# Weight conversion tied to the steps of the first stage, four input buffers, and a row kept on four partitions

## The chip, the cores and the metric

The kernel runs on all 8 cores of one Trainium2 chip. Every core takes one sequence of the batch (2048 tokens of 2048 features) and all the weights; the cores exchange nothing. The time is device microseconds of the slowest core.

## The reference, cut to what matters

One block of a network: a gated recurrent mixer, then a mixture of 16 experts (4 of them used per token, by a router) and one shared expert. The inputs are float32, x of shape (8, 2048, 2048).

```python
# part 1: mixer
n = layernorm(x)
r, f, c = silu(n @ Wr), sigmoid(n @ Wf), silu(n @ Wc)
h[t] = f[t] * h[t-1] + (1 - f[t]) * c[t]       # an associative scan over the tokens
y = r * rmsnorm(h) * ln_scale @ Wo
x = x + layernorm(y)
# part 2: experts, for n = layernorm(x)
comb = the 4 largest sigmoid scores of the router, divided by their sum, else 0
routed = sum over e of comb[:, e] * ((silu(n @ Wg[e].T) * (n @ Wu[e].T)) @ Wd[e].T)
x = x + layernorm(routed + shared expert)
```

## The kernel before

Every operation goes through a small scheduler (`KBuild.op`): it gives each engine its instructions in the order in which the program is written, and adds waits on counting semaphores. A tile's last writer and its readers are kept in a `Res` object. A DMA waits, besides, for the one that last used its semaphore: 6 semaphores serve SyncE's queue (SP), 4 ScalarE's and 4 GpSimd's (POOL), so that at most 4 of POOL's DMAs are under way. Engines and queues run strictly in order. `barrier` makes every engine wait for all work so far, except for POOL's DMAs.

**Weight conversion.** The weights come as float32 and are used as bf16. `d2d` (line 281) copies them from one place in device memory to another, and the DMA converts on the way; POOL issues it. All of it is written at the very start: first f, c, r and o (each 8 pieces of 256 rows, 1 MB of bf16), then 17 experts, each with 4 pieces of wg, 4 of wu (1 MB each) and 2 of wd (2 MB each). In units of 1 MB that is 32 for the four square matrices and 12 for each expert, 236 in all.

**Stage A1** (`a1_tiles`, line 364; 16 tiles of 128 tokens, two at a time): SP loads two tiles of x (line 367) into two buffers, VectorE takes mean and variance (line 307), normalises to bf16 (line 338), TensorE transposes (line 383), ScalarE copies to `x_n1T`. The two buffers are free again when VectorE has normalised them. A barrier follows.

**Stage A2** (loop over M = 0 to 15, line 512; one M is 128 of the 2048 features): SP loads three panels of 512 KB, `pan_f`, `pan_c` and `pan_r`, each with one buffer (line 516), and they wait for the whole converted matrix. For g = 0 to 3 (512 tokens each) TensorE makes f, c and r with 16 matmuls each (line 530), ScalarE and VectorE apply the activations. Then `emit_sq(M-1)` (line 550) squares h of the M before, sums it over the 128 features by a matmul with ones (line 555) and adds the row to `sqacc`, one partition of 2048 numbers (line 566). Then `emit_scan(M)` runs the scan on VectorE, and line 579 multiplies its result into `p_bf`. After the loop `emit_sq(15)`, then 1/sqrt(mean + eps) on the one-partition row (lines 591, 595, 598), which goes to memory (line 601). A barrier follows.

**Stage A3** loads that row to all 128 partitions as `rstd_bc` (line 631) and then, for 4 slices of 512 tokens and M = 0 to 15, loads a 512 KB panel `pano` of the converted o matrix (line 639, two buffers), multiplies (line 648), and scales by `rstd_bc` (line 655, two PSUM buffers). Transposes, layernorm and the residual follow per slice. Then comes the router.

**Stage C** runs the 17 experts for two chunks of 1024 tokens. `load_T` (line 861) loads the converted weights in halves into two slots; the matmuls are at lines 928, 950 and 986.

Of the kernel before, what the change touches and what calls it, by code (L numbers as in the profile page):

```python
# [14 lines left out]
D = 2048  # L15
# [31 lines left out]
class KBuild:  # L47
# [20 lines left out]
    def barrier(self):  # L68
        targets = [(s, self.counts[s]) for s in self.sems
                   if self.counts[s] > 0 and not s.startswith("d_gpsimd")]  # L70
        for e in ENGINES:
# [126 lines left out]
def build_nc(debug=()):  # L198
# [39 lines left out]
    with ExitStack() as st:  # L238
# [42 lines left out]
        def d2d(dst, srcap, rows, piece):  # L281
            toks = []
            for a in range(0, rows, piece):
# [4 lines left out]
                    dma=True))  # L288
# [3 lines left out]
        t_wat = {w: d2d(wat_scr[w], wmap_in[w], D, 256) for w in "fcro"}  # L292
        t_wg, t_wu, t_wd = [], [], []
        for e in range(NE):
            t_wg.append(d2d(wg_scr[e * D:(e + 1) * D, :],
                            wg_in[e * D:(e + 1) * D, :], D, 512))
            t_wu.append(d2d(wu_scr[e * D:(e + 1) * D, :],
                            wu_in[e * D:(e + 1) * D, :], D, 512))
            t_wd.append(d2d(wd_scr[e * FF:(e + 1) * FF, :],
                            wd_in[e * FF:(e + 1) * FF, :], FF, 512))  # L300
# [53 lines left out]
        dump = sb("dump", [128, D], F32, scA1)  # L354
        xtile = [sb(f"xtile{i}", [128, D], F32, scA1) for i in range(2)]
        xn1t = [sb(f"xn1t{i}", [128, D], BF16, scA1) for i in range(2)]
        dump1 = sb("dump1", [128, D], F32, scA1)
        r_xtile = [Res(f"xtile{i}", fenceA) for i in range(2)]
        r_xn1t = [Res(f"xn1t{i}", fenceA) for i in range(2)]
        r_dump1 = Res("dump1", fenceA)  # L360
        dumps = [dump, dump1]
        r_dumps = [r_dump, r_dump1]

        def a1_tiles(tp):
            for i in range(2):
                tt = tp + i
                k.op("sync", lambda q, tt=tt, xb=xtile[i]: q.dma_start(
                    out=xb[:], in_=x_in[tt * 128:(tt + 1) * 128, :]),
                    writes=[r_xtile[i]], dma=True)
            for i in range(2):  # L370
                ln_pre(xtile[i], r_xtile[i], i)
            for i in range(2):
                ln_post(i)
            for i in range(2):
                ln_apply(xtile[i][:], r_xtile[i], xn1t[i][:], r_xn1t[i], i)
# [47 lines left out]
        r_pan = {w: Res(f"pan_{w}", fenceA) for w in "fcr"}  # L423
# [702 lines left out]
```

How the kernel before makes its waits and increments, by code:

```python
            def th2(engine, wl=wl):  # L74
                for sh, v in wl:
                    engine.wait_ge(sh, v)
# [67 lines left out]
        def thunk(engine, wl=wait_list, fn=fn, ih=inc_handle, ia=inc_amt):  # L144
            for sh, v in wl:
                engine.wait_ge(sh, v)
            last = fn(engine)
            assert last is not None, "op fn must return last instruction"
            last.then_inc(ih, ia)
# [22 lines left out]
            def fthunk(engine, wl=wl):  # L172
                for sh, v in wl:
                    engine.wait_ge(sh, v)
# [6 lines left out]
                def qthunk(engine, pend=pend):  # L181
                    for sh, v in pend:
                        engine.wait_ge(sh, v)
```

## Time and profile before

| what | value |
|---|---|
| five runs | 9389.62, 9389.65, 9779.55, 10422.53, 10479.74 us |
| median of the five | 9779.55 us |
| profiled execution | 9406.65 us |
| its span (core 4, the slowest) | 9405.1 us; the 8 cores 9372.4 to 9405.1 us |
| A1, until the first panel load | 0 to 709 us |
| A2, until the row is stored | 709 to 2733 us |
| A3 and router | 2733 to about 3487 us |
| expert stage with its ends | about 3487 to 9405 us |
| granted TensorE clock, mean of the span | 0.902 (core 4) |

The profiled execution lies 17 us (0.18%) above the two lowest of the five runs. Times below are of core 4, in microseconds from the start of its span. A row of the timeline reads: start, duration, engine, line, operation, result<-source, size, count, and in brackets how long the engine sat idle before it and what it then waited for. SPq and POOL rows of `DMA_DIRECT2D` are the issue of a DMA, not its transfer.

### The profile page before, as it was taken

Reading aid. Unit: us, or ns where it says so; the run is one execution under the profiler, and the core shown is the slowest. Engines: PE = TensorE matmul, PEld = TensorE weight load, DVE = VectorE, ACT = ScalarE, POOL = GpSimd, SP = SyncE. Lnnn points to the kernel's source line nnn. Section 1 sums busy time; section 2 is a strip of 40 time slices with the busy share of each in tenths; the row PEclk is TensorE's granted clock in tenths of the full one; section 3 lists DMA queues with packets and bytes.
Section 4 is the critical chain, followed back from the end, with each engine's and each line's share of the span. In section 5 each row is a group of like instructions: output and inputs, shape, how many; then the busy total and the mean of one; then the engine's idle time right before and its main releaser. Section 6 shows DMA issues by size and latency. Waiting matters only on the chain.

```text
span 9405.1 us, 82722 instructions; the slowest of 8 cores (9372.4 to 9405.1 us)
## 1 busy us (share of the span) xinstructions
PE 6930.0 (74%) x30876; PEld 3118.1 (33%) x31488; DVE 2533.0 (27%) x4601; ACT 638.1 (7%) x1038; POOL 100.7 (1%) x206
## 2 busy tenths in 40 slices
PE   0002443344654539999999999996999999999997
PEld 0001111111222214444444444443444444444443
DVE  0111322331444322223222232223223232232223
ACT  0000000000101100000000000001000000000001
POOL 0000000000000000000000000000000000000000
PEclk9997676666777769999999999998999999999997
DMA  9999999999213332222222222214222222222222
GB/s 120 126 127 118 115 116 117 117 116 115 48 50 130 129 112 74 77 91 74 77 74 79 90 74 77 74 63 154 77 74 74 87 82 77 74 74 89 79 74 90
DMA packets 266995, 866.63 MB, mean 92 GB/s; under 512 B 43729, under 2 KB 52049, under 8 KB 248657
## 3 DMA queue, kind: packets, MB, share of 16 engines
q0 software_dynamic: 10784, 247.48, 23.7%
q1 hardware_dynamic: 167154, 399.91, 13.1%
q10 hardware_dynamic: 88672, 213.92, 6.0%
q8 instruction: 266, 4.36, 0.2%
q14 instruction: 119, 0.97, 0.0%
HBM read 1066.64 MB, written 289.55 MB: 144 GB/s over the span
## 4 chain that ended last, share of the span: by engine, by line
PE 69%; DMA 12%; another core or an unknown queue 10%; DVE 5%; issue 2%; ACT 1%; DVEq 0%; SPq 0%; ACTq 0%
PE ps L928 20%; PE ps L950 20%; PE ps L986 20%; PE ps L530 6%; DMA pan_f<-wf_scr 5%; DMA xtile<-x_in 3%; PE ps L648 2%; DVE bnb L307 2%; DMA pano<-wo_scr 1%; DMA x1r<-x_scr 1%; DMA slot<-wg_scr 1%; PE ps_sq L555 0%; PE ps_bf L710 0%; DVE u L962 0%
## 5 line engine op out<-in xcount | busy, mean ns | idle before, releaser
L928 PE MATMUL ps<-xs,slot 128*128 128x512 bf16 x8530 | 1879.7, 380 | 109.2 <-DMA slot<-wg_scr 100.2
L986 PE MATMUL ps<-a_bf,slot 128*128 128x512 bf16 x8528 | 1886.2, 381 | 70.2 <-DVE a_bf L967 58.3
L950 PE MATMUL ps<-xs,slot 128*128 128x512 bf16 x8530 | 1886.5, 381 | 9.3
L928 PEld LDWEIGHTS ps<-xs,slot 128*128 128x128 bf16 x8704 | 852.7, 98 | 1130.5 <-issue 108.7
L986 PEld LDWEIGHTS ps<-a_bf,slot 128*128 128x128 bf16 x8704 | 852.0, 98 | 1104.4 <-issue 115.3
L950 PEld LDWEIGHTS ps<-xs,slot 128*128 128x128 bf16 x8704 | 854.5, 98 | 1036.1 <-issue 39.4
L962 DVE TENSOR_TENSOR u<-ps,comb_bc 128x512 f32<-128x512 f32 x512 | 354.1, 692 | 2885.9 <-PE ps L950 2885.9
L1003 DVE TENSOR_TENSOR y_acc<-y_acc,ps 128x512 f32<-128x512 f32 x1024 | 704.2, 688 | 1113.4 <-PE ps L986 1113.4
L938 ACT ACTIVATE silu_g<-ps 128x512 bf16<-128x512 f32 x544 | 324.8, 597 | 5146.4 <-PE ps L928 5146.3
L383 PE MATMUL ps_bf<-idb,xn1t 128*128 128x128 bf16 x256 | 32.4, 305 | 675.1 <-DVE xn1t L338 644.7
L530 PE MATMUL ps<-x_n1T,pan_c 128*128 128x512 bf16 x1024 | 259.4, 412 | 353.4 <-DMA pan_c<-wc_scr 353.4
L530 PE MATMUL ps<-x_n1T,pan_f 128*128 128x512 bf16 x960 | 263.3, 422 | 327.7 <-DMA pan_f<-wf_scr 292.5
L530 PE MATMUL ps<-x_n1T,pan_r 128*128 128x512 bf16 x1024 | 253.3, 404 | 338.6 <-DMA pan_r<-wr_scr 338.6
L967 DVE TENSOR_TENSOR a_bf<-u,silu_g 128x512 bf16<-128x512 f32 x512 | 354.6, 693 | 57.1 <-DVE u L962 7.7
L540 DVE TENSOR_SCALAR f<-f 128x512 f32<-128x512 f32 x64 | 27.2, 425 | 1040.6 <-ACT f L537 1040.6
L648 PE MATMUL ps<-p_bf,pano 128*128 128x512 bf16 x1000 | 234.3, 389 | 75.2 <-DMA pano<-wo_scr 68.8
L530 PEld LDWEIGHTS ps<-x_n1T,pan_c 128*128 128x128 bf16 x1024 | 105.9, 104 | 498.6 <-issue 397.2
L530 PEld LDWEIGHTS ps<-x_n1T,pan_f 128*128 128x128 bf16 x1024 | 107.3, 106 | 493.9 <-issue 398.6
L530 PEld LDWEIGHTS ps<-x_n1T,pan_r 128*128 128x128 bf16 x1024 | 104.5, 103 | 479.1 <-issue 374.0
L383 PEld LDWEIGHTS ps_bf<-idb,xn1t 128*128 128x128 bf16 x256 | 24.7, 137 | 682.4 <-issue 682.4
L307 DVE BATCH_NORM_STATS2 bnb<-xtile 128x6 f32<-128x512 f32 x64 | 44.4, 694 | 618.9 <-DMA xtile<-x_in 613.2
L555 PE MATMUL ps_sq<-Hbuf,ones 128*1 128x512 f32 x128 | 104.0, 909 | 131.6 <-ACT Hbuf L551 84.4
(98 smaller groups left out, 1883.9 us busy)
## 6 DMA issues: line engine op xcount, KB each, us to landing
wg_scr<-wg_in POOLq DMA_DIRECT2D x68, 1024.0 KB, 51.6
wu_scr<-wu_in POOLq DMA_DIRECT2D x68, 1024.0 KB, 40.4
wd_scr<-wd_in POOLq DMA_DIRECT2D x34, 2048.0 KB, 54.9
slot<-wg_scr ACTq DMA_DIRECT2D x34, 2048.0 KB, 15.0
slot<-wg_scr SPq DMA_DIRECT2D x34, 2048.0 KB, 13.9
slot<-wu_scr ACTq DMA_DIRECT2D x34, 2048.0 KB, 16.2
slot<-wu_scr SPq DMA_DIRECT2D x34, 2048.0 KB, 14.0
slot<-wd_scr SPq DMA_DIRECT2D x34, 2048.0 KB, 12.4
```

The costliest lines, as they stand in the source:

```text
L307: k.op("vector", lambda v, j=j, bnb=bnb, xt=xt: v.bn_stats(out=bnb[:, j, :], in_=xt[:, j * 512:(j + 1) * 512]), reads=[r_xt], writes=[r_bnb])
L383: last = t.transpose(out=ps_bf[:, j * 128:(j + 1) * 128], in_=x1t[:, kt * 128:(kt + 1) * 128], identity=idb[:])
L530: last = t.matmul(out=pp[:], lhsT=pan[wn][:, kt * 128:(kt + 1) * 128], rhs=x_n1T[:, kt, g * 512:(g + 1) * 512], start=(kt == 0), stop=(kt ...
L555: k.op("tensor", lambda t, j=j: t.matmul(out=ps_sq[0:1, :], lhsT=ones[:], rhs=Hbuf[:, j * 512:(j + 1) * 512], start=True, stop=True), read ...
L648: last = t.matmul(out=ps[pb][:], lhsT=pano[M % 2][:, kt * 128:(kt + 1) * 128], rhs=p_bf[:, kt, sl * 512:(sl + 1) * 512], start=(kt == 0), ...
L928: last = t.matmul(out=ps[pi][:], lhsT=slot[si_g][:, kt * FF + ft * 128: kt * FF + (ft + 1) * 128], rhs=xs[:, kt, sl2 * 512:(sl2 + 1) * 512 ...
L938: s.activation(out=silu_g[:, ft, sl2 * 512:(sl2 + 1) * 512], in_=ps[pi][:], func=AF.Silu),
L950: last = t.matmul(out=ps[pi][:], lhsT=slot[si_u][:, kt * FF + ft * 128: kt * FF + (ft + 1) * 128], rhs=xs[:, kt, sl2 * 512:(sl2 + 1) * 512 ...
L962: v.tensor_tensor(out=u512[:], in0=ps[pi][:], in1=comb_bc[:, ssl2], op=OP.mult),
L967: v.tensor_tensor(out=a_bf[:, ft, ssl2], in0=u512[:], in1=silu_g[:, ft, ssl2], op=OP.mult),
L986: last = t.matmul(out=ps[pi][:], lhsT=slot[si_d][:, fk * D + ht * 128: fk * D + (ht + 1) * 128], rhs=a_bf[:, fk, sl2 * 512:(sl2 + 1) * 512 ...
L1003: v.tensor_tensor(out=y_acc[:, ht, ssl2], in0=y_acc[:, ht, ssl2], in1=ps[pi][:], op=OP.add),
```

## The change

It has four parts, and a small one at the end.

1. The conversion of f, c, r and o stays at the start. That of expert e is written in iteration M = e of A2 (e below 16), and its pieces wait for the first r matmuls of that iteration (`[mmt]`, g = 0). Expert 16's is written after `emit_sq(15)` and waits for TensorE to be that far. The 4 semaphores of POOL's queue stay.
2. `xtile` gets four buffers in the place of two, and the loads of a pair are issued before the pair ahead of it is worked on. Two unused tiles go.
3. `pan_r` gets two buffers; `pan_f` and `pan_c` keep one. Loads of panels, of `pano` and of the experts wait for the pieces that they read, no longer for the whole matrix.
4. The row of sums is kept as four pieces of 512 numbers on partitions 0, 32, 64 and on a tile `sqacc3` of its own. It is stored raw, by four DMAs, each of which waits for the one before (all write `row_scr`). Scale, square root and reciprocal are done after the broadcast load, on the 128 x 2048 tile `rstd_bc`.

```diff
@@ d2d and the experts' conversion
-        def d2d(dst, srcap, rows, piece):
+        def d2d(dst, srcap, rows, piece, deps=()):
...
-                    dma=True))
+                    dma=True, extra_deps=deps))
...
-        t_wat = {w: d2d(wat_scr[w], wmap_in[w], D, 256) for w in "fcro"}
-        t_wg, t_wu, t_wd = [], [], []
-        for e in range(NE):
-            t_wg.append(d2d(wg_scr[e * D:(e + 1) * D, :],
...
+        t_wat = {w: d2d(wat_scr[w], wmap_in[w], D, 256) for w in "fcr"}
+        t_wat["o"] = d2d(wat_scr["o"], wmap_in["o"], D, 256)
...
+        def emit_expert_d2d(e, deps):
+            t_wg[e] = d2d(wg_scr[e * D:(e + 1) * D, :],
+                          wg_in[e * D:(e + 1) * D, :], D, 512, deps)
...
@@ A1
+        xtile = [sb(f"xtile{i}", [128, D], F32, scA1) for i in range(4)]
...
+                if tp + 2 + i < 16:
+                    a1_load(tp + 2 + i)
...
+        a1_load(0)
+        a1_load(1)
         for tp in range(0, 16, 2):
             a1_tiles(tp)
@@ A2
-                    extra_deps=t_wat[wn], writes=[r_pan[wn]], dma=True)
+                    extra_deps=[t_wat[wn][M // 2]], writes=[r_pan[wn][mpw]],
+                    dma=True)
...
+                if g == 0 and M < NE:
+                    emit_expert_d2d(M, [mmt])
...
         emit_sq(KT - 1)
-
-        k.op("vector", lambda v: v.tensor_scalar(
-            out=sqacc[0:1, :], in0=sqacc[0:1, :], scalar1=1.0 / D,
...
+        emit_expert_d2d(16, [k.barrier_token_tensor()])
...
+        for j in range(4):
+            srcx = sqacc3[0:1, :] if j == 3 else sqacc[j * 32:j * 32 + 1, :]
+            k.op("sync", lambda q, j=j, srcx=srcx: q.dma_start(
+                out=row_scr[0:1, j * 512:(j + 1) * 512], in_=srcx),
+                reads=[r_sqacc3 if j == 3 else r_sqacc],
+                writes=[r_rowscr], dma=True)
@@ A3
+        k.op("vector", lambda v: v.tensor_scalar(
+            out=rstd_bc[:], in0=rstd_bc[:], scalar1=1.0 / D, scalar2=EPS,
+            op0=OP.mult, op1=OP.add), reads=[r_rbc], writes=[r_rbc])
+        k.op("scalar", lambda s: s.activation(
+            out=rstd_bc[:], in_=rstd_bc[:], func=AF.Sqrt),
+            reads=[r_rbc], writes=[r_rbc])
+        k.op("vector", lambda v: v.reciprocal(rstd_bc[:], rstd_bc[:]),
+             reads=[r_rbc], writes=[r_rbc])
```

POOL's queue, from the last pieces of o to expert 0 (wg_scr is the copy of its gate weights), before:

```order
L287 DMA wo_scr<-wo 32x16384 [waits d_gpsimd3]
L287 DMA wg_scr<-wg_in 32x16384 [waits d_gpsimd0]
L287 DMA wg_scr<-wg_in 32x16384 [waits d_gpsimd1]
L287 DMA wg_scr<-wg_in 32x16384 [waits d_gpsimd2]
L287 DMA wg_scr<-wg_in 32x16384 [waits d_gpsimd3]
L287 DMA wu_scr<-wu_in 32x16384 [waits d_gpsimd0]
```

The same place now, down to expert 1; d_gpsimd waits are for an earlier DMA of the same queue, c_tensor is for TensorE:

```order
L291 DMA wo_scr<-wo 32x16384 [waits d_gpsimd3]
L291 DMA wg_scr<-wg_in 32x16384 [waits c_tensor,c_vector,c_scalar,d_sync0,d_sync1,d_sync2,d_sync3,d_sync4,d_sync5,d_gpsimd0]
L291 DMA wg_scr<-wg_in 32x16384 [waits d_gpsimd1]
L291 DMA wg_scr<-wg_in 32x16384 [waits d_gpsimd2]
L291 DMA wg_scr<-wg_in 32x16384 [waits d_gpsimd3]
L291 DMA wu_scr<-wu_in 32x16384 [waits d_gpsimd0]
...
L291 DMA wd_scr<-wd_in 64x16384 [waits d_gpsimd1]
L291 DMA wg_scr<-wg_in 32x16384 [waits c_tensor,d_gpsimd2]
```

The order of the copies is the same; the first piece of each expert now waits for TensorE (and expert 0's for the end of A1), and the rest follow it.

SP's queue in A2, two iterations (the panels), before:

```order
L516 DMA pan_f<-wf_scr 128x2048 [waits d_sync3,c_tensor]
L516 DMA pan_c<-wc_scr 128x2048 [waits c_tensor]
L516 DMA pan_r<-wr_scr 128x2048 [waits c_tensor]
L516 DMA pan_f<-wf_scr 128x2048 [waits d_sync0,c_tensor]
L516 DMA pan_c<-wc_scr 128x2048 [waits c_tensor]
L516 DMA pan_r<-wr_scr 128x2048 [waits c_tensor]
```

And now:

```order
L531 DMA pan_f<-wf_scr 128x2048 [waits d_sync3,c_tensor]
L531 DMA pan_c<-wc_scr 128x2048 [waits c_tensor]
L531 DMA pan_r<-wr_scr 128x2048
L531 DMA pan_f<-wf_scr 128x2048 [waits d_sync0,c_tensor]
L531 DMA pan_c<-wc_scr 128x2048 [waits c_tensor]
L531 DMA pan_r<-wr_scr 128x2048 [waits d_gpsimd1]
```

`pan_r` no longer waits for TensorE, and stands where it stood, behind `pan_c`.

SP's queue from the end of A2 into A3 (row_scr is the stored row), before and then now:

```order
L601 DMA row_scr<-sqacc 1x2048 [waits c_vector]
L631 DMA rstd_bc<-row_scr 128x2048 [waits c_tensor,c_vector,c_scalar,d_sync0,d_sync1,d_sync2,d_sync3,d_sync4,d_sync5]
L639 DMA pano<-wo_scr 128x2048 [waits d_gpsimd0,d_gpsimd1,d_gpsimd2,d_gpsimd3]
L639 DMA pano<-wo_scr 128x2048
L639 DMA pano<-wo_scr 128x2048 [waits d_sync5,c_tensor]
```

The second piece, of the changed program:

```order
L616 DMA row_scr<-sqacc 1x512 [waits c_vector]
L616 DMA row_scr<-sqacc 1x512 [waits d_sync3]
L616 DMA row_scr<-sqacc 1x512 [waits d_sync4]
L616 DMA row_scr<-sqacc 1x512 [waits c_vector,d_sync5]
L648 DMA rstd_bc<-row_scr 128x2048 [waits c_tensor,c_vector,c_scalar,d_sync0,d_sync1,d_sync2,d_sync3,d_sync4,d_sync5]
L664 DMA pano<-wo_scr 128x2048 [waits d_gpsimd0]
L664 DMA pano<-wo_scr 128x2048
L664 DMA pano<-wo_scr 128x2048 [waits d_sync2,c_tensor,d_gpsimd1]
```

One store became four in a chain, each waiting for the DMA semaphore of the one before.

## Rows read from the trace of the kernel before

**Rows 1.** The page, the span in 40 slices of 235 us.

```profile
DMA  9999999999213332222222222214222222222222
```

**Rows 2.** Stretches: us, busy us by engine (instructions), granted clock, DMA share, GB/s.

```profile
73.00:338.00 265.00, 12.14 (x96) 9.28 (x96) 28.70 (x54) 14.64 (x19) 12.28 (x25) 1.00 1.00 127
709.00:2326.00 1617.00, 629.09 (x2305) 241.45 (x2354) 400.01 (x1110) 103.44 (x152) 66.78 (x134) 0.69 1.00 116
```

**Rows 3.** DMA queues, 709 to 2326 us, SP's: packets, MB, share.

```profile
q1 hardware_dynamic: 5184, 18.88, 5.3%
```

**Rows 4.** Tiles pan_f, pan_c, pan_r, 709 to 2326 us: 12 loads each, issue to landing.

```profile
DMA to landing us min/median/max: 36.6/38.2/42.2
DMA to landing us min/median/max: 63.9/67.9/73.1
DMA to landing us min/median/max: 94.0/98.3/101.7
```

**Rows 5.** Timeline of one iteration of A2, SP's issues, VectorE's last add, TensorE's first r.

```profile
1107.86 0.32 SPq L516 DMA_DIRECT2D pan_f<-wf_scr  x1
...
1127.08 0.68 DVE L566 TENSOR_TENSOR sqacc<-sqacc,ps_sq 1x512 f32<-1x512 f32 x1 [2.19 <-PE ps_sq L555]
...
1216.56 6.00 PE L530 MATMUL ps<-x_n1T,pan_r 128*128 128x512 bf16 x16 [30.68 <-DMA pan_r<-wr_scr]
...
1246.82 0.32 SPq L516 DMA_DIRECT2D pan_f<-wf_scr  x1
```

**Rows 6.** Timeline, SP: first panel loads of iterations 0, 12, 13, 14.

```profile
709.19 0.33 SPq L516 DMA_DIRECT2D pan_f<-wf_scr  x1
...
2326.10 0.32 SPq L516 DMA_DIRECT2D pan_f<-wf_scr  x1
...
2439.05 0.32 SPq L516 DMA_DIRECT2D pan_f<-wf_scr  x1
...
2506.68 0.32 SPq L516 DMA_DIRECT2D pan_f<-wf_scr  x1
```

**Rows 7.** Timeline, POOL's issues: the start, the last of o's waits, wd of experts 4 and 15.

```profile
1.53 2.09 POOL L287 DMA_DIRECT2D wf_scr<-wf  x4 [0.84 <-POOLq L199]
15.45 0.49 POOL L287 DMA_DIRECT2D wf_scr<-wf  x1 [11.83 <-DMA wf_scr<-wf]
...
338.56 0.49 POOL L287 DMA_DIRECT2D wg_scr<-wg_in  x1 [10.35 <-DMA wo_scr<-wo]
...
886.31 0.54 POOL L287 DMA_DIRECT2D wd_scr<-wd_in  x1 [9.84 <-DMA wu_scr<-wu_in]
...
2222.07 0.50 POOL L287 DMA_DIRECT2D wd_scr<-wd_in  x1 [11.15 <-DMA wu_scr<-wu_in]
```

**Rows 8.** Timeline, VectorE's statistics in A1: tiles 0 and 1.

```profile
110.60 3.08 DVE L307 BATCH_NORM_STATS2 bnb<-xtile 128x6 f32<-128x512 f32 x4 [110.60 <-DMA xtile<-x_in]
142.27 3.09 DVE L307 BATCH_NORM_STATS2 bnb<-xtile 128x6 f32<-128x512 f32 x4 [27.96 <-DMA xtile<-x_in]
```

**Rows 9.** Timeline, end of A2: last adds of M = 14 and 15, store, broadcast load.

```profile
2660.33 0.68 DVE L566 TENSOR_TENSOR sqacc<-sqacc,ps_sq 1x512 f32<-1x512 f32 x1 [2.13 <-PE ps_sq L555]
...
2714.76 0.68 DVE L566 TENSOR_TENSOR sqacc<-sqacc,ps_sq 1x512 f32<-1x512 f32 x1 [2.19 <-PE ps_sq L555]
...
2733.15 0.28 SPq L601 DMA_DIRECT2D row_scr<-sqacc  x1
2734.67 0.34 SPq L631 DMA_DIRECT2D rstd_bc<-row_scr  x1
```

**Rows 10.** The DMA view, issues: KB each, median us to landing; then SP's wait.

```profile
pano<-wo_scr SPq DMA_DIRECT2D x64, 512.0 KB, 3.6
xrt<-x_in SPq DMA_DIRECT2D x16, 1024.0 KB, 8.2
...
SPq L146 <- DMA rb_sb<-rb_in: 8.9, 1, 8.9
```

**Rows 11.** Timeline, VectorE in A3: the scaling of M = 3 in the first slice.

```profile
2760.36 0.69 DVE L655 TENSOR_TENSOR y2s<-ps,rstd_bc 128x512 f32<-128x512 f32 x1 [2.76 <-PE ps L648]
```

More of the change, by code:

```diff
@@ L81, in barrier, with barrier_token_tensor @@
                     know[s] = v
+    def barrier_token_tensor(self):
+        sem = "c_tensor"
+        return Token(sem, self.counts[sem], {sem: self.counts[sem]})
     def fence(self):
@@ L353, in build_nc, with a1_load @@
         scA1 = st.enter_context(ExitStack())
-        dump = sb("dump", [128, D], F32, scA1)
-        xtile = [sb(f"xtile{i}", [128, D], F32, scA1) for i in range(2)]
+        xtile = [sb(f"xtile{i}", [128, D], F32, scA1) for i in range(4)]
         xn1t = [sb(f"xn1t{i}", [128, D], BF16, scA1) for i in range(2)]
-        dump1 = sb("dump1", [128, D], F32, scA1)
-        r_xtile = [Res(f"xtile{i}", fenceA) for i in range(2)]
+        r_xtile = [Res(f"xtile{i}", fenceA) for i in range(4)]
         r_xn1t = [Res(f"xn1t{i}", fenceA) for i in range(2)]
-        r_dump1 = Res("dump1", fenceA)
-        dumps = [dump, dump1]
-        r_dumps = [r_dump, r_dump1]
+        def a1_load(tt):
+            b4 = tt % 4
+            k.op("sync", lambda q, tt=tt, xb=xtile[b4]: q.dma_start(
+                out=xb[:], in_=x_in[tt * 128:(tt + 1) * 128, :]),
+                writes=[r_xtile[b4]], dma=True)
         def a1_tiles(tp):
             for i in range(2):
[L366 to L369, printed above, removed]
+                if tp + 2 + i < 16:
+                    a1_load(tp + 2 + i)
             for i in range(2):
-                ln_pre(xtile[i], r_xtile[i], i)
+                b4 = (tp + i) % 4
+                ln_pre(xtile[b4], r_xtile[b4], i)
             for i in range(2):
@@ L412, in build_nc @@
         tmpA = sb("tmpA", [128, 512], F32, scA2)
-        sqacc = sb("sqacc", [1, S], F32, scA2)
-        pan = {w: sb(f"pan_{w}", [128, KT * 128], BF16, scA2)
-               for w in "fcr"}
+        sqacc = sb("sqacc", [128, 512], F32, scA2)
+        sqacc3 = sb("sqacc3", [1, 512], F32, scA2)
+        pan = {w: [sb(f"pan_{w}{i}", [128, KT * 128], BF16, scA2)
+                   for i in range(2 if w == "r" else 1)] for w in "fcr"}
         r_f0b = [Res(f"f0_{i}", fenceA) for i in range(2)]
@@ L422, in build_nc @@
         r_sqacc = Res("sqacc", fenceA)
-        r_pan = {w: Res(f"pan_{w}", fenceA) for w in "fcr"}
+        r_sqacc3 = Res("sqacc3", fenceA)
+        r_pan = {w: [Res(f"pan_{w}{i}", fenceA)
+                     for i in range(2 if w == "r" else 1)] for w in "fcr"}
         def emit_scan(M, f0, c0, r_f0, r_c0):
@@ L560, in emit_sq @@
                     if Mprev == 0:
[L561 to L570 removed]
+                        k.op("vector", lambda v, dst=dst: v.tensor_copy(
+                            out=dst, in_=ps_sq[0:1, :]),
+                            reads=[r_pssq], writes=[rdst])
+                    else:
+                        k.op("vector", lambda v, dst=dst: v.tensor_tensor(
+                            out=dst, in0=dst, in1=ps_sq[0:1, :], op=OP.add),
+                            reads=[r_pssq, rdst], writes=[rdst])
             if M > 0:
@@ L874, in load_T @@
                              [:, half * 8:(half + 1) * 8, :]),
-                         extra_deps=t_w, writes=[r_slot[si][half]], dma=True)
+                         extra_deps=t_w[half * 2:half * 2 + 2],
+                         writes=[r_slot[si][half]], dma=True)
             else:
@@ L886, in load_T @@
                              [:, half * 4:(half + 1) * 4, :]),
-                         extra_deps=t_w, writes=[r_slot[si][half]], dma=True)
+                         extra_deps=t_w[half:half + 1],
+                         writes=[r_slot[si][half]], dma=True)
             return si
```

52 lines of the change are left out of this document (22 added, 30 removed).

## The prediction

> **What bounds the kernel now.** I read the 40 slices first. The DMA line stands at 9 for the first ten slices, until about 2350 us, and at 1 to 4 almost everywhere after [rows 1]. From about 3487 us TensorE works at full clock, and the change leaves that part alone but for narrower waits on copies that are long done there. So the question is the first 2800 us.
>
> The stretches say who fills the DMA engines. In A1 VectorE is busy 28.7 of 265 us and TensorE 12, with a DMA share of 1.00; in A2 up to 2326 us the share is 1.00 again, with TensorE busy 629 of 1617 us at a mean granted clock of 0.69 [rows 2]. SP's own loads take 5.3% of the engines [rows 3]; the rest is POOL's weight conversion, one 1 MB unit after another at some 10 us.
>
> Next the loads that wait behind it. The three panels of one iteration are issued within 7 us and land 38, 68 and 98 us after their issues [rows 4]: one after another, about 33 us each. A panel of the same 512 KB lands in 3.6 us in A3, where POOL is silent [rows 10]. Iterations 0 to 11 of A2 take (2326.1 - 709.2) / 12 = 134.7 us each; the one from 2439.1 to 2506.7, with no conversion beside it, takes 67.6 [rows 6]. In A1 a tile of x lands about every 35 us (110.6, then 142.3 within a pair) [rows 8]. So the conversion sets the pace of A1 and of A2 until about 2400 us, though nobody needs the experts' weights before 3400.
>
> **A1.** Only the 32 units of f, c, r and o stay at the start. The wait that ended at 338.6 us is for the last piece of o [rows 7]; with x streaming without a break, I take 346 us. The first tile lands at 110.6, as before. One more each 34 us (between the 31.7 of the row and the 37 of a first load) puts tile 7 at about 348 us. From there nothing is in the way: two tiles of x in A3 land in 8.2 us [rows 10], and VectorE needs 28.7 / 3 = 9.6 us for a pair, since 54 instructions are three pairs [rows 2]; with gaps, 12. Five pairs and some 6 us of transposes and copies give 348 + 60 + 6 = 414 us for the end of A1, against 709. The last panel has to come and three groups of matmuls run, at the low clock about 6 us each [rows 5]: the first r matmuls of M = 0 end at about 432. I call that moment T(0); T(M) is the same in iteration M. The bounds are 420 and 460.
>
> **A2.** POOL may start expert M at T(M). What one iteration then costs is the smaller of two times. First, the panels. T is 1216.56 + 6.00 = 1222.6 in the row, and the next `pan_f` is issued 24.2 us later [rows 5]. `pan_r` is issued 6.9 us behind it and lands 98.3 us after that, if copies run all the time: T + 129.4 [rows 4]. With 6 us for the matmuls that is the measured 134.7, within a microsecond. Second, the end of the copies. Experts followed each other at (2222.07 - 886.31) / 11 = 121.4 us [rows 7]. A fresh start costs more: the first unit of the kernel ended 13.9 us after its issue (1.53 to 15.45) where later ones take some 10 [rows 7], so 4 us. Copies end at T + 0.6 + 4 + 121.4 + 0.7 = T + 126.7. There most of `pan_r` is in, and what is left comes fast: T + 127. With 6 us of matmuls an iteration takes 133 us, almost what it took. T(15) = 432 + 15 x 133 = 2427.
>
> The bounds: upwards 134.7, since an iteration never waits for the copies themselves. Downwards, copies that start in bursts and run at 9.2 us a unit (issue gaps of 8.7 plus half a microsecond occur) give 110 + 1 + 6, about 118.
>
> The scan does not bind. In the undisturbed iteration the chain of scan, activations and squares takes 67.6 us [rows 6]; it fits under the waits for panels.
>
> **The second buffer of `pan_r`** I cost at nothing. Its load is still issued behind that of `pan_c`, which waits for TensorE, so it leaves SP 3 us earlier at most, and then stands behind two panels on the same engines. The Trainium skill ("Trainium Kernel Development and Optimization", Best Practices) says to double-buffer so that transfers overlap compute. By that rule the third panel wait would go; by the rows above, 98 us from issue to landing with the other two ahead, it stays. The rule's outcome is a rival below.
>
> **From A2 into A3.** After T the old iteration reached the last add of its squares at 1127.8, with T at 1107.86 - 24.2 = 1083.7: T + 44 [rows 5]. From the last add of M = 14 to that of M = 15 it was 2715.4 - 2661.0 = 54.4 us [rows 9], nearly all of it scan. So the row of sums is complete at T(15) + 98. Before, 17.7 us of scaling, root and reciprocal followed until the store at 2733.15, and 1.5 us later SP issued the broadcast load [rows 9]. The 17.7 us go from here. In their place stand four stores in a chain, and the copies of experts 15 and 16 run beside them: POOL is busy until T(15) + 126.7 + 121 = T(15) + 248. A tiny load at the start, beside the copies, cost 8.9 us [rows 10]. I take 4 x 8.9 = 36 us; the bounds are 6 us (four times 1.5) and 60. "DMA: Bandwidth & Descriptors" of the Trainium skill (Anatomy of one DMA) gives about 2 us of fixed cost for a small DMA; by that figure the chain would be an estimated 8 us and the forecast unchanged within 10, since the copies last longer. The store alone took 1.5 us, near the page; the 8.9 us were measured beside copies, and they decide here.
>
> Then T(15) + 134: the broadcast load, 1 MB in 128 rows like a tile of x, 36 us, to T + 170. The first `pano` behind it takes 33 us (T + 203), the second another 33 (T + 236), the third is freed when the copies end (T + 249). The new scaling, root and reciprocal on 128 x 2048 need about as long as on one partition (17 us, as VectorE and ScalarE work on all partitions at once) and lie beside the wait for the first `pano`. If that cover were gone they would cost up to 17 us. M = 3 of A3 is scaled at T(15) + 259.6, and from there the cadence is the old one. Before, that was at 2760.4 [rows 11].
>
> **The sum.** 432 + 1995 + 259.6 = 2686.6 in place of 2760.4: 74 us less. In parts: T(0) was at about 709 + 2 + 98 + 6 = 815 [rows 4, 6], so the start comes 383 us earlier. From there to the complete row it took 2715 - 815 = 1900 us, with the last three to four iterations undisturbed; now none is, and it takes 1995 + 98 = 2093: 193 us back. From the row to M = 3 of A3 it took 45 us and takes 161.6: 117 back. 9406.65 - 74 = 9333 for the profiled execution. The two lowest of the five runs lie 17 us under the profiled one, and it is this level that I forecast, not the median of 9779.55, which takes in higher runs of the same kernel. 9333 - 17 = 9316 us, or 0.8% under 9389.6.
>
> **The rivals.**
>
> *The double buffer works.* `pan_r` waits for nothing and hides. An iteration is 134.7 less 31 us, 104; copies are then the slower ones, and pile up until 432 + 17 x 121.4, about 2496 us. A3, begun at 1992 + 134 = 2126, has by then had `pano` panels at 33 us each and done some ten. Before, ten were done at about 2760.4 + 7 x 4 = 2788. That gives 290 us less, about 9100. Against it speak the landings of 98 us [rows 4] and SP's order.
>
> *The copies run faster in bursts.* All cores pause and start near T, and the rate is bound by something that recovers. At 124 us an iteration, 15 x 9 = 135 us more are won: about 9181. The first units ran at 9.6 us, against 10.1 in A2 [rows 7]; SP's 5.3% explains that difference [rows 3], so little speaks for it.
>
> *The gain is given back whole.* An iteration stays at 134.7 and A1 ends late (T(0) = 460): T(15) = 2480, and 20 us less than before remain: about 9369. The change moves the copies out of A1 and does not shrink them, so this is near.
>
> *Slower: copies spill into A3.* POOL's copies slow down when each expert must start afresh and SP's queue is never empty. At 144 us an expert they end at 432 + 17 x 144 = 2880, while the iterations stay at 134.7 and A3 begins at 2452 + 134 = 2586. Its panels come at 33 us each until 2880, 8 of them, where M = 8 was done at about 2780 before. That is about 105 us slower, 9495. It turns to a loss from some 138 us an expert (11.5 us a unit): then the copies end at 2780 and A3 has done five. Units in A1 took 10.5 us beside x; in A2 none was that slow on average [rows 7].
>
> **How the numbers follow.** Forecast, 9316, 0.72; double buffer, 9100, 0.03; faster copies, 9181, 0.08; given back, 9369, 0.12; spill, 9495, 0.05. The likeliest alone spans 9270 to 9355. For 8 in 10 the range must take in "given back" and most of the unknown in the iteration (133 down to about 126, 15 times, is 105 us): 9210 to 9390. About 2% is what a measurement of this kernel can tell from no change. Faster by more than that is under 9202: three quarters of the faster copies, the double buffer, a little of the forecast's tail, 0.10. Slower by more than that is over 9577, the worse half of the spill, 0.03. The rest, 0.87, is within 2%.
>
> **What would show it.** Right: the first panel load near 414 us; iterations near 133 us, with the waits for all three panels still there; POOL's last issue about 2650; the DMA line at 9 except for one slice around 400 us; the first `pano` about 200 us after T(15). Wrong: iterations under 120 us or over 136; waits for `pan_r` gone; copies that last into the second slice of A3; expert stages that differ from before.

## The result, and the profile after

The changed kernel was faster by 2.8%: 9120.36 us at its lowest, where the kernel before had 9386.11. The ratio is 0.9717, with a 95% interval of 0.9689 to 0.9745. I had forecast 9316 us, 0.8% faster, and a range that ended at 9210; the result lies 90 us below the range. (The medians, 9699.51 us of 6 runs and 9776.68 of 10, take in executions in which some cores ran at a lower granted clock, and ratios and times below are of the other executions or, where a kernel had none, of its other cores.)

The profiled execution took 9120.36 us with a span of 9118.8 on core 1; the eight cores lie between 9076.9 and 9118.8. Rows of the changed kernel are of core 1 where no other is named; those of the kernel before are of core 4. Of the slices of its page only the first third differs from before:

```profile
PE   0233444444155389999999999978999999999997
...
DMA  9799999999933232222222222223222222222222
```

Where DMA stood at 9 for ten slices [rows 1], it now has one 7 (the pause at the end of A1) and nine more slices of 9. Up to there I was right. The expert stage is unchanged: on core 0 it starts with the load of `xs` at 3454.48 before and at 3182.20 now, and lasts 5925 and 5927 us to the end of the span. All of the gain lies ahead of it.

SP's issues give the steps (timeline, columns as in [rows 6]):

```profile
402.63 0.33 SPq L531 DMA_DIRECT2D pan_f<-wf_scr  x1
...
442.60 0.32 SPq L531 DMA_DIRECT2D pan_f<-wf_scr  x1
...
1431.83 0.32 SPq L531 DMA_DIRECT2D pan_f<-wf_scr  x1
1435.28 0.32 SPq L531 DMA_DIRECT2D pan_c<-wc_scr  x1
1435.64 0.75 SPq L531 DMA_DIRECT2D pan_r<-wr_scr  x1
1554.03 0.32 SPq L531 DMA_DIRECT2D pan_f<-wf_scr  x1
...
2346.42 33.70 SPq L616 DMA_DIRECT2D row_scr<-sqacc  x4
2389.95 0.35 SPq L648 DMA_DIRECT2D rstd_bc<-row_scr  x1
```

A1 ends at 402.6 in place of 709.2, as I had worked out (414). `pan_r` now leaves 0.4 us behind `pan_c`, so the second buffer does what it says. But the iteration between the two `pan_f` of the middle takes 122.2 us; I had said 133, against 134.7 before.

Its waits for panels, with the last one of the iteration ahead, in TensorE's timeline:

```profile
1401.91 5.66 PE L548 MATMUL ps<-x_n1T,pan_r 128*128 128x512 bf16 x16 [18.55 <-DMA pan_r<-wr_scr]
...
1468.21 4.95 PE L548 MATMUL ps<-x_n1T,pan_f 128*128 128x512 bf16 x16 [17.63 <-DMA pan_f<-wf_scr]
...
1498.10 5.35 PE L548 MATMUL ps<-x_n1T,pan_c 128*128 128x512 bf16 x16 [24.95 <-DMA pan_c<-wc_scr]
...
1523.45 6.33 PE L548 MATMUL ps<-x_n1T,pan_r 128*128 128x512 bf16 x16 [19.99 <-DMA pan_r<-wr_scr]
```

The same waits for `pan_f` and `pan_c` before; that for `pan_r` was 30.68 us [rows 5]:

```profile
1145.46 3.57 PE L530 MATMUL ps<-x_n1T,pan_f 128*128 128x512 bf16 x8 [18.56 <-DMA pan_f<-wf_scr]
...
1180.73 5.15 PE L530 MATMUL ps<-x_n1T,pan_c 128*128 128x512 bf16 x16 [29.55 <-DMA pan_c<-wc_scr]
```

All three waits are still there, shorter by 1, 5 and 11 us: the later the panel, the more. T is 1401.91 + 5.66 = 1407.6, and `pan_r`, the last, lands at T + 115.9 where I had T + 127. POOL's issues of the same iteration:

```profile
1408.15 1.96 POOL L291 DMA_DIRECT2D wg_scr<-wg_in  x4 [55.27 <-PE ps L548]
1421.94 0.49 POOL L291 DMA_DIRECT2D wu_scr<-wu_in  x1 [11.84 <-DMA wg_scr<-wg_in]
...
1463.50 0.51 POOL L291 DMA_DIRECT2D wd_scr<-wd_in  x1 [11.38 <-DMA wu_scr<-wu_in]
1472.86 0.50 POOL L291 DMA_DIRECT2D wd_scr<-wd_in  x1 [8.86 <-DMA wu_scr<-wu_in]
1530.35 1.96 POOL L291 DMA_DIRECT2D wg_scr<-wg_in  x4 [56.98 <-PE ps L548]
```

The copies start 0.6 us after T and run at some 10 us a unit while both cores of a pair copy (more on that below). Over the whole stage the tiles' landings say the same: `pan_c` 62.3 us and `pan_r` 87.4 after their issues (medians), where [rows 4] had 67.9 and 98.3.

The head of A3, in VectorE's and TensorE's timeline:

```profile
2428.21 1.23 DVE L651 TENSOR_SCALAR rstd_bc<-rstd_bc 128x2048 f32<-128x2048 f32 x1 [79.07 <-DMA rstd_bc<-row_scr]
...
2432.82 12.95 DVE L657 RECIPROCAL rstd_bc<-rstd_bc 128x2048 f32<-128x2048 f32 x1 [3.38 <-ACT rstd_bc L654]
...
2458.40 6.47 PE L674 MATMUL ps<-p_bf,pano 128*128 128x512 bf16 x16 [110.04 <-DMA pano<-wo_scr]
...
2497.71 0.69 DVE L681 TENSOR_TENSOR y2s<-ps,rstd_bc 128x512 f32<-128x512 f32 x1 [3.49 <-PE ps L674]
```

The last row is M = 3 of A3; it stood at 2760.36 [rows 11]. That is 262.7 us earlier, where I had 74. The new scaling, root and reciprocal take 17.6 us, lie inside the wait for the first `pano`, and cost nothing. In POOL's timeline the last copy is now issued 81 us later than before. First the kernel before, then the one after, with its first expert ahead:

```profile
2353.02 0.51 POOL L287 DMA_DIRECT2D wd_scr<-wd_in  x1 [9.29 <-DMA wu_scr<-wu_in]
```

```profile
418.91 1.94 POOL L291 DMA_DIRECT2D wg_scr<-wg_in  x4 [117.66 <-PE ps L548]
...
2433.75 0.51 POOL L291 DMA_DIRECT2D wd_scr<-wd_in  x1 [10.15 <-DMA wu_scr<-wu_in]
```

I had this issue at about 2650. The copies of o end at about 342 (q0 moves nothing in the window 340 to 350), and expert 0 starts at 418.9: some 77 of the 81 us are this one pause, which all cores make together. The pauses between experts in A2, for which I had charged about 12 us each, cost the copies next to nothing. This is most of the miss. What remains to be done once the copies are over is what shrank: 3450.2 - 2353.0 = 1097 us before, 3190.5 - 2433.8 = 757 after, up to the load of `xs` (3450.2 and 3190.5).

### The profile page after: what moved, and what is told of

It reads as the page before. It is cut to its first block, busy times and chain, and to the rows that moved or that the text cites. A ratio compares the mean times of both kernels' runs of the same rounds, so it can differ in the third digit from the quotient of the medians.

```text
span 9118.8 us, 83157 instructions; the slowest of 8 cores (9076.9 to 9118.8 us)
## 1 busy us (share of the span) xinstructions
PE 6945.3 (76%) x31488; PEld 3114.0 (34%) x31488; DVE 2531.5 (28%) x4601; ACT 639.3 (7%) x1038; POOL 100.4 (1%) x206
## 4 chain that ended last, share of the span: by engine, by line
PE 73%; another core or an unknown queue 11%; DMA 9%; DVE 4%; issue 2%; ACT 1%; DVEq 0%; SPq 0%; ACTq 0%
PE ps L1014 21%; PE ps L956 21%; PE ps L978 21%; PE ps L548 7%; DMA pan_f<-wf_scr 6%; PE ps L674 2%; DVE bnb L315 2%; DMA pano<-wo_scr 1%; DMA slot<-wg_scr 1%; DMA x1r<-x_scr 1%; DMA xtile<-x_in 0%; PE ps_bf L736 0%; DMA ones<-ones_f 0%; ACT xn2st L744 0%
## 5 line engine op out<-in xcount | busy, mean ns | idle before, releaser
L548 PE MATMUL ps<-x_n1T,pan_c 128*128 128x512 bf16 x1024 | 264.3, 417 | 371.3 <-DMA pan_c<-wc_scr 371.3
L548 PE MATMUL ps<-x_n1T,pan_r 128*128 128x512 bf16 x1024 | 264.8, 418 | 307.8 <-DMA pan_r<-wr_scr 307.8
L548 PE MATMUL ps<-x_n1T,pan_f 128*128 128x512 bf16 x1024 | 263.4, 416 | 271.8 <-DMA pan_f<-wf_scr 271.8
L674 PEld LDWEIGHTS ps<-p_bf,pano 128*128 128x128 bf16 x1024 | 99.3, 100 | 316.5 <-issue 213.2
L736 PE MATMUL ps_bf<-idb,xn2b 128*128 128x128 bf16 x256 | 32.4, 305 | 211.3 <-DVE xn2b L346 180.4
```

Source lines behind the costliest of these rows:

```text
L548: last = t.matmul(out=pp[:], lhsT=pan[wn][mpw][:, kt * 128:(kt + 1) * 128], rhs=x_n1T[:, kt, g * 512:(g + 1) * 512], start=(kt == 0), stop ...
L674: last = t.matmul(out=ps[pb][:], lhsT=pano[M % 2][:, kt * 128:(kt + 1) * 128], rhs=p_bf[:, kt, sl * 512:(sl + 1) * 512], start=(kt == 0), ...
```

## The experiments

The first question was why copies that pause lose no time: because a neighbour core uses what the paused one leaves, or because a core's own copies run faster after a pause, or because of the second buffer. Later ones were what each part is worth, and what sets the waits for panels. Each text names its theories. All times are of the slowest core. The runs came in three groups on different chips; the kernel before took 9381.64 us in the first, 9335.33 to 9337.68 in the second and 9337.53 to 9339.29 in the third.

**One core alone, and one pair.** The kernel before, on core 0 and, with ids = [0, 1], on cores 0 and 1. Only sequence 0 (sequences 0 and 1) is computed, and the host repeats it; a core's own work is the same.

```diff
-    in_maps = [_in_map(inputs, b, shared) for b in range(NCORES)]
-    res = run_bass_kernel_spmd(nc, in_maps, core_ids=list(range(NCORES)))
+    ids = [0]
+    in_maps = [_in_map(inputs, b, shared) for b in ids]
+    res = run_bass_kernel_spmd(nc, in_maps, core_ids=ids)
```

> The kernel before, run on core 0 alone (the other seven cores do nothing; the output holds sequence 0 only). Theory N (memory shared with a neighbour sets the pace of the copies): with the neighbour silent a unit of 1 MB, 10.1 us before, takes at most 7 us, the copies end by about 1650 us instead of 2400, and the three panels of an iteration land well under 38, 68 and 98 us after their issues. Theory B (the pace is the core's own DMA engines, and a burst is faster by itself): a unit still takes 9.6 to 10.1 us and the copies end near 2400 us; iterations of A2 stay near 134 us.

> The kernel before on cores 0 and 1 only. Theory N with the pair as the unit that shares: a unit takes 10 us as with eight cores, iterations 134 us. If the memory of the whole chip is what is shared, two cores alone get the pace of one core alone (7 us or less). Theory B: 10 us, as with one core.

One core: 8373.86 us. Its copies run at double pace; POOL's timeline at the start of the kernel:

```profile
15.22 0.49 POOL L287 DMA_DIRECT2D wf_scr<-wf  x1 [4.50 <-DMA wf_scr<-wf]
20.69 0.49 POOL L287 DMA_DIRECT2D wf_scr<-wf  x1 [4.98 <-DMA wf_scr<-wf]
25.64 0.49 POOL L287 DMA_DIRECT2D wf_scr<-wf  x1 [4.46 <-DMA wf_scr<-wf]
30.49 0.49 POOL L287 DMA_DIRECT2D wc_scr<-wc  x1 [4.35 <-DMA wf_scr<-wf]
35.35 0.49 POOL L287 DMA_DIRECT2D wc_scr<-wc  x1 [4.37 <-DMA wf_scr<-wf]
```

Four units in 35.35 - 15.22 = 20.1 us are 5.03 us each, where eight cores took 10.0 for the same four and 10.1 in A2. And yet the DMA engines read as busy in both cases. The slices of the page of this run, then those of the pair's:

```profile
DMA  9999980023331222122212221322222212221222
GB/s 233 236 227 224 226 195 25 22 90 127 129 126 67 79 83 86 65 82 83 86 64 83 83 83 63 146 81 83 72 75 86 83 69 77 86 83 67 79 83 101
```

```profile
DMA  9999999999213332222222222214222222222222
GB/s 120 127 127 117 116 116 118 116 116 116 48 52 126 127 118 75 75 80 90 77 75 75 77 90 79 75 54 146 86 83 75 77 75 82 87 75 77 75 78 104
```

A DMA share of 9 stands beside 230 GB/s with one core and beside 118 with two: the share tells that packets are in the engines, not how fast they go. The pair took 9373.68 us and all eight cores 9381.64, so nothing beyond the pair is shared that matters here: the limit is something that cores 0 and 1 have in common. `pan_r` lands 46.3 us after its issue alone, 96.5 in the pair. The Trainium skill ("HBM Reference", Specifications (TRN2)) says that two cores share one memory's bandwidth, and tells us to time a DMA-bound change with both at work; the two runs agree. I call it the pair's memory below, by that page: the runs show that the pair shares the limit, not which part of the chip it is.

**The pair in the changed kernel.** With this the trace of the changed kernel can be read again, on two neighbours. The q0 rows of the DMA view in two windows of 10 us give what each core's copies did. Core 2 in 1394 to 1404, then core 3 in the same window:

```profile
q0 software_dynamic: 11, 0.00, 0.1%
```

```profile
q0 software_dynamic: 96, 2.10, 103.4%
```

Core 3 wrote 2.10 MB while core 2 stood still, against 1.05 in the 10 us before. POOL's timeline of core 3 shows the same:

```profile
1383.51 1.96 POOL L291 DMA_DIRECT2D wg_scr<-wg_in  x4 [66.00 <-PE ps L548]
1396.89 0.49 POOL L291 DMA_DIRECT2D wu_scr<-wu_in  x1 [11.42 <-DMA wg_scr<-wg_in]
1401.82 0.49 POOL L291 DMA_DIRECT2D wu_scr<-wu_in  x1 [4.44 <-DMA wg_scr<-wg_in]
1407.44 0.49 POOL L291 DMA_DIRECT2D wu_scr<-wu_in  x1 [5.13 <-DMA wg_scr<-wg_in]
1416.94 0.49 POOL L291 DMA_DIRECT2D wu_scr<-wu_in  x1 [9.01 <-DMA wg_scr<-wg_in]
```

Core 2 begins its expert at 1403.06. Until then core 3's units follow each other in some 5 us, and then in 9.5. In 1494 to 1504 it is the other way round: core 3 moved nothing and core 2 1.57 MB. The cores of each pair start their experts 11 to 20 us apart (cores 0 to 7 at 1396.9, 1408.2, 1403.1, 1383.5, 1401.1, 1387.3, 1387.6, 1399.4). So the pair's memory is almost never idle, and an iteration costs what the pair's 24 units cost: 24 x 5.03 = 121 us. The kernel before, whose copies made no pause, took 121.4 us for the same 24, panels included [rows 7]. The cores' means are 120.6 to 122.2.

**One buffer for `pan_r` again**, in the changed kernel.

```diff
-                   for i in range(2 if w == "r" else 1)] for w in "fcr"}
+                   for i in range(1)] for w in "fcr"}
```

> The changed kernel with one buffer for pan_r instead of two, nothing else. If the second buffer does nothing (pan_r stands behind pan_c anyway): iterations of A2 stay at 120 to 122 us, all at 9120 to 9130 us. If it is what made the iterations shorter than I forecast: iterations go to about 133 us and the kernel to about 9290.

Cores 4 to 7 took 9097.0 to 9114.9 us in the profiled execution; the same cores of the changed kernel took 9085.3 to 9105.2, and its eight 9076.9 to 9118.8. Iterations average 121.0 to 122.1 us. The second buffer does nothing that can be seen. (`pan_r` leaves 3 us later and lands 3 us sooner after it: 83.9 against 87.0 on core 4.)

**The gate taken out, and the gate alone.** First the changed kernel with all copies at the start (parts 2 to 4 without part 1), then the kernel before with the gate and nothing else.

```diff
@@ changed kernel, copies at the start
+        for e in range(NE):
+            emit_expert_d2d(e, ())
...
-                if g == 0 and M < NE:
-                    emit_expert_d2d(M, [mmt])
...
-        emit_expert_d2d(16, [k.barrier_token_tensor()])
@@ kernel before, gate alone
-            t_wg.append(d2d(wg_scr[e * D:(e + 1) * D, :],
...
+        def emit_expert_d2d(e, deps):
...
+                if g == 0:
+                    emit_expert_d2d(M, [mmt])
```

> The changed kernel without its first part: all copies of the experts at the start as before; four x buffers, two of pan_r and the split row stay. Theory N: copies are the pace until about 2400 us whatever the buffers do; A2 starts near 640 us instead of 709, iterations 134 us until 2400, then 67; about 60 us less than before, 9330. Rival (the buffers did it, the gate little): below 9200.

> The kernel before with the first part of the change alone: the copies of expert e wait for iteration e of A2. Two x buffers, one of pan_r, the row as it was. If the gate is nearly all of the gain: A2 starts near 450 us (the uncontended pairs of A1 load and compute in turn), iterations 121 us, the end 9140 to 9170 us. If it needs the other parts: above 9250.

Without the gate: 9320.66 us against 9381.64 of the kernel before, 61 less, as expected. Its first panel load leaves at 626.47, 83 us sooner (the four buffers of x), its iterations take 135.5, and its last copy is issued at 2353.54, as before: A1 and A2 still run behind all of the copies. The gate alone: 9067.58 (one execution) against 9335.33 to 9337.68, a ratio of 0.971. SP's timeline:

```profile
415.20 0.33 SPq L519 DMA_DIRECT2D pan_f<-wf_scr  x1
...
454.90 0.32 SPq L519 DMA_DIRECT2D pan_f<-wf_scr  x1
...
577.21 0.32 SPq L519 DMA_DIRECT2D pan_f<-wf_scr  x1
...
2123.68 0.32 SPq L519 DMA_DIRECT2D pan_f<-wf_scr  x1
...
2335.43 0.28 SPq L609 DMA_DIRECT2D row_scr<-sqacc  x1
2346.09 0.34 SPq L639 DMA_DIRECT2D rstd_bc<-row_scr  x1
```

I had expected 9140 to 9170 and missed by some 80, about half of it because the kernel before is itself 46 us faster on this chip. The gate alone gives all that the whole change gives (0.971 and 0.9717). Parts 2 to 4 are worth 61 us without the gate and nothing beside it. Some of it is the row: one store of the finished row takes 2346.09 - 2335.43 = 10.7 us to the broadcast, the changed kernel's four in a chain take 43.5. The chain costs more than it saves with the 17.7 us of arithmetic ahead of the store. The last copy is issued at 2398.77 with the gate alone, 35 us sooner than in the changed kernel, though A1 ends 13 us later; what of that is the chip and what the four `x` loads in flight was not looked into.

**The changed kernel on one core.** The edit of the first experiment, so only sequence 0 is computed.

> The changed kernel on core 0 alone (sequence 0 only), beside b_core0 at 8374 us. Theory N: a unit takes 5.0 to 5.4 us, an expert's copies end some 64 us after they start, the iterations of A2 take 68 to 74 us, held by the scan or by panels, not 121; the kernel takes 8050 to 8130 us. If the 121 us come from the gate itself (its start and its tail) and not from shared memory, iterations stay over 90 us.

8133.84 us, 4 above my range and 240 under the kernel before on one core (on another chip, where the kernel before on eight cores is 46 us faster), and iterations of some 74 us (panel loads at 283.82, 358.34 and 431.27). Alone, an expert's 12 units need 60.4 us and the chain of an undisturbed iteration 67.6 [rows 6], so the iteration takes little more than its own work.

**Runs of 1024 numbers.** If a panel's packet waits for a copy's packet at each turn, short packets of the copies should free the panels. Each copy was written as a pattern of three dimensions, in the changed kernel with and without the gate.

```diff
+        def chunked(ap):
+            if ap.shape[-1] == 1024:
+                return ap.rearrange("(n two) c -> two n c", two=2)
+            return ap.rearrange("n (two c) -> two n c", two=2)
...
-                    g.dma_start(out=dst[a:b, :], in_=srcap[a:b, :]),
+                    g.dma_start(out=chunked(dst[a:b, :]),
+                                in_=chunked(srcap[a:b, :])),
```

> The changed kernel with every copy read and written in runs of 1024 numbers (4 KB read, 2 KB written) instead of 16384, same bytes. Theory R (an engine serves its queues packet by packet, so a panel's packet waits for one packet of a copy, 3.4 us of it now): panels land under 10 us after their issues, iterations fall to 67 to 75 us, copies pile up behind them and end near 2500 us as before; the kernel takes 8250 to 8450 us. If a panel's wait is set by the bytes in flight and not by packet size: landings and iterations as before, 9120. If small packets make the copies slow (over 12 us a unit): slower than 9120.

> The same with small packets, and all copies issued at the start without the gate. Theory R: the gate is then not needed; A1 ends near 230 us, iterations 67 to 75 us, the expert stage begins near 2200 us and the copies end near 2450 us beside it; 8100 to 8250 us, less than with the gate. If copies and panels still hold each other up: within 100 us of the gateless kernel's 9320.

The first half of the theory held at once, the second fell. With the gate the kernel took 9054.79 us (ratio 0.9698, 0.967 to 0.9727). `pan_r` lands 9.0 us after its issue and iterations take 66.7 on the mean. But TensorE then waits elsewhere. The page's slices and its queue:

```profile
PE   1477774433129999999997575559999999999997
...
DMA  6553345545545545555555544532222222222222
...
q0 software_dynamic: 969888, 250.86, 21.5%
```

969888 packets for 250.86 MB are 259 bytes each, not the 2 KB that I had written, and a unit takes 15 to 28 us. The last copy is issued at 5865.18, and the experts wait for their weights (the 5s in the PE line). Without the gate, cores 0 to 3 took 8982 to 9044 us in two executions. I had expected 8250 to 8450 and 8100 to 8250. Why this pattern is cut so small I did not try to find out.

**Runs of 4096 and 8192 numbers.** The same idea with two plain copies for each piece, each taking every other run, so that a packet is a run.

```diff
+                r = 4096 // dst.shape[-1]
+                dv = dst[a:b, :].rearrange("(n two r) c -> two n (r c)",
+                                           two=2, r=r)
+                sv = srcap[a:b, :].rearrange("(n two r) c -> two n (r c)",
+                                             two=2, r=r)
...
+                        g.dma_start(out=dv[h], in_=sv[h]),
```

In the kernel before:

> The kernel before, with each piece of a copy made as two plain copies of every other run of 4096 numbers (16 KB read, 8 KB written, a quarter of the old packet; two dimensions, so that all 16 engines take part). Everything else as before: no gate, two x buffers. Theory R (a panel's packet waits for one packet of a copy): a panel takes 33 / 4, some 8 to 11 us instead of 33, A1 ends near 230 us, iterations 67 to 75 us, the expert stage begins near 2250 us, the copies end between 2400 and 2700 us beside it; 8150 to 8350 us. Rival (small runs are split again, as in a_chunk, and the copies turn slow): 8800 to 9300.

In the changed kernel without its gate, with it, and without it at 8192:

> The changed kernel without its gate, with the same copies of 4096 numbers. Theory R: as b_c4096 and up to 60 us faster by the x buffers, the pieces waited for singly and the row; 8100 to 8300 us.

> The changed kernel with its gate and copies of 4096 numbers. Theory: the copies are held back to one expert per iteration of some 70 us only at the start, fall behind, and run on as without the gate, ending about 100 us later; 8150 to 8400 us, not faster than ng_c4096. If the gate still wins 200 us with small packets, its gain has another cause than the pace of the panels.

> As ng_c4096 with runs of 8192 numbers, half the old packet. Theory R: a panel takes 16 to 20 us, pan_r lands some 50 us after pan_f is issued, iterations 24 + 50 + 6 = 80 us; the end 100 to 250 us after that of ng_c4096. If any run under some limit gives the same: equal to ng_c4096.

| kernel | us | against before | `pan_r` lands after | iteration | row stored | `xs` load |
|---|---|---|---|---|---|---|
| before + 4096 | 8906.56 | 0.9538 (0.9497 to 0.9579) | 32.0 | 68.8 | 1522.8 | 2981.0 |
| no gate + 4096 | 8874.33 | 0.9547 (0.94 to 0.9693) | 34.2 | 70 | 1433.1 | 2960.1 |
| changed + 4096 | 8866.46 | 0.949, one execution | 33.7 | 68.7 | 1404.6 | 2945.0 |
| no gate + 8192 | 8948.03 | 0.958, one execution | 54.0 | 87 | 1802.9 | 3011.9 |

The landing of `pan_r` goes with the run: 98.3 us at 16384 numbers, 54.0 at 8192, 32 to 34 at 4096. The copies themselves are hardly slower: the last is issued at 2407.98 in the first kernel of the table, and was at 2353.02 on another chip, 2% sooner. The copy's packet is the length of its run: the profile's pages count 21568 packets of q0 at 8192 numbers and 36672 at 4096, 15104 more for the same 247.49 MB, one for each 16 KB. My reading is that a packet of a load waits for about one packet of the copy. One straight line fits the landings, an estimate from the first two: 9.7 us, and 44.3 more for each 8192 numbers, gives 31.9 at 4096, and the packets of 259 bytes took 9.0. The bytes under way are no rival: at 8192 and 4096 numbers the same four DMAs of half the size are in flight. The Trainium skill ("DMA: Bandwidth & Descriptors", Queues, rings and completion order) says that a DMA engine takes turns between rings at the granularity of a packet; these landings agree. With 4096 numbers A2 is finished 1210 to 1330 us sooner, with 8192 some 930. All four still missed (I had expected 8150 to 8350 of the first), because A3 now runs beside the copies. The first one's time lies in the range that I had given to the rival (small runs are split again and the copies turn slow, 8800 to 9300), but the packet count and the end of the copies refute that cause. At 8192 I had expected `pan_r` after some 50 us and iterations of 80. The stretches of the changed kernel with 4096, to the end of A1, to the row and to `xs` (columns as in [rows 2]):

```profile
0.00:331.00 331.00, 90.52 (x469) 48.05 (x470) 97.30 (x219) 45.47 (x63) 31.79 (x63) 0.95 0.99 150
331.00:1404.00 1073.00, 801.27 (x2987) 300.88 (x2985) 562.61 (x1541) 129.93 (x195) 90.24 (x179) 0.84 1.00 125
1404.00:2944.00 1540.00, 425.60 (x1666) 187.32 (x1666) 283.46 (x539) 87.52 (x152) 84.08 (x167) 0.61 0.80 125
```

From the row to the load of `xs` it took 3450.2 - 2733.2 = 717 us before, here 1540. In 1700 to 1800 us, with a store of `xn2` under way, the DMA view has

```profile
q0 software_dynamic: 1614, 10.88, 96.8%
q1 hardware_dynamic: 3174, 0.81, 4.6%
```

A `xn2` store has rows of 256 bytes: 3174 packets carry 0.81 MB, beside 1614 of the copies. So the turns are not strictly one for one, but the short packets still pass at the pace of the long ones. In the kernel before with 4096 the slowest of these stores lands after 262.8 us (8.8 before, where the copies were over by then). The loads behind it on SP's queue wait too. The longest wait for a `pano` is 264 to 268 us in the three kernels with 4096 and 66.1 in the one with 8192. In the kernel before with 4096 (the waits of A3; total, times, longest):

```profile
PE ps L654 <- DMA pano<-wo_scr: 478.5, 38, 267.5
```

The lowest time is the changed kernel's with 4096: 8866.46 us in one execution, a ratio of 0.949 to the kernel before on its chip, where the changed kernel has 0.9717 on its own. The kernel before with 4096 beats both kernels too, with an interval. With short packets no worth of the gate can be told (8866.46 with it, 8874.33 without).

## Why the prediction was wrong

**The end of A1 and T(0)** held: 402.6 for 414, and 418.3 for 432.

**The second buffer, and the waits for panels** held. The buffer's run shows no effect, and all three waits stayed (271.8, 371.3 and 307.8 us in the whole stage).

**"Copies end at T + 0.6 + 4 + 121.4 + 0.7 = T + 126.7"**, with 133 us for an iteration, is the step that failed. The last panel landed at T + 115.9 in the iteration read above, and the mean iteration was 122.2, 0.8 us over the 121.4 of copies that never pause, where I had charged 11.6. I took 10.1 us a unit as a property of the core's own copies, and charged the core with its pause: the start, the tail and the 6 us of matmuls. The unit takes 5.03 us alone; 10.1 is half of a memory shared by two. What a core leaves unused its neighbour takes up at once. The term should have read 24 x 5.03 = 121 us for the pair, and it is a floor that the iteration met. 15 x 10.8 = 162 us of the miss of 189 at M = 3 (262.7 - 74) come from here, 14 from T(0), and 13 from A3's head.

**My bounds** for an iteration, 118 and 134.7 us, took in the truth, but the range for the whole went down only to 126 (15 x 7 = 105 us under the forecast, 9210), without a reason. I gave the case "the copies run faster in bursts" 0.08, at 124 us an iteration and 9181 us in all. Of the rivals its iteration was the nearest, and its time was off by 61 us; its mechanism, a rate that recovers in the pause, isn't what happened. I argued it away with a "rate bound by something that recovers" and looked for it in the first units after a start. There all cores start together, at 9.6 us a unit, so they could not show it. The view that would have shown it is the same window on two neighbouring cores, in a stretch where one of them pauses; before the change no core paused until about 2400 us. The double buffer's number, 9100, came within 20 us of the result by luck: its mechanism is refuted, with the waits for `pan_r` still there and the time unchanged with one buffer.

**The row and A3's head** were right in kind. With T(15) = 2250.9 the row was complete at T + 98, as said. The store chain took 43.5 us for 36, the broadcast 38 for 36, the first `pano` ran at T + 207 for T + 203, and M = 3 was scaled at T + 247 for T + 259.6. The last differs since the copies of experts 15 and 16 also ended earlier, by about T + 230 for T + 248. The figure of 2 us that the prediction took from the Trainium skill ("DMA: Bandwidth & Descriptors", Anatomy of one DMA) stands there for DMAs that GpSimd issues, and these stores are SyncE's; here four of them took 5.2 us to the broadcast with no copies beside them (the run with the gate taken out) and 43.5 with copies.

**The sum** put A2's loss at 193 us, since no iteration is undisturbed any more. Measured, T(0) to the complete row took 2349.2 - 418.3 = 1930.9 us where it took 1900: a loss of 31. The start came 815 - 418.3 = 397 us sooner, A3's head gave back 104 (148.6 us from the row to M = 3, for 45), and 397 - 31 - 104 = 262. The profiled executions differ by 9406.65 - 9120.36 = 286; the other 24 lie in the expert stage, mostly on core 4 of before, which lost some 20 us there to a granted clock of 0.81 in the window 9200 to 9320. Core 0 had no such spell and shows 272 us up to `xs` and nothing after.

**The point of the change**, then. The pair's memory needs some 2400 us for the copies in either kernel: they end at about 2405 us before, and at about 2480 now with the pause of 77 us. Before, A1 and 12 iterations of A2 ran behind them, and the last iterations and all of A3 came when the memory was free. The gate lends the memory to A1 for these 77 us, and then A2 runs to its end beside the copies, where a core's pauses are free because the neighbour fills them. The runs of the gate alone, of one core and of the pair, and the windows on cores 2 and 3, show it.

Two things stay open. Whether a pair in step would lose its pauses was not tried: the 11 to 20 us between neighbours are read, not made. And an `xn2` store of longer rows beside 4096-number copies was not tried either; it is where the 1540 us of A3 would have to come down.

## What to carry to other kernels

Before a pause in a shared resource is charged, find out who else uses it: a rate that doubles with one core alone is the neighbour's, and a pause costs only when all who share are idle. The floor is then the sharers' work together, here 24 units. And where a background copy runs beside small loads, the length of its packets sets what every packet of theirs waits: shorten the copy's runs first, with plain two-dimensional copies, and check the packet count; then look for transfers of very short rows in what comes next.

## What the runs showed of the hardware

- A converting copy of 1 MB takes 5.03 us with one core and 10.1 with its neighbour copying too; six more cores add nothing (9373.68 us for two cores, 9381.64 for eight).
- A DMA share near 100% stands beside 233 GB/s (one core) and beside 120 (two).
- A 512 KB panel behind two others lands after 98.3, 54.0, 32 to 34 or 9.0 us, beside copies in runs of 16384, 8192 or 4096 numbers, or in packets of 259 bytes.
- A pattern of three dimensions with an outermost 2 came out in packets of 259 bytes, and a unit took 15 to 28 us in place of 10.
- A store in rows of 256 bytes, 4.4 us with the memory free, landed after up to 262.8 us beside copies in runs of 4096 numbers.
- Small DMAs beside full-length copies took 8.9 to 13.6 us each, by SP's waits; the same four stores with no copies beside them reached the broadcast in 5.2 us.
